# Row sums of the seven half products on POOL instead of VectorE

### What does this kernel compute?

```
def _gat_layer(x, W, a_src, a_dst, b, src, dst, n_nodes):
    h = x @ W
    e = leaky_relu((h @ a_src)[src] + (h @ a_dst)[dst], 0.2)
    w = exp(e - segment_max(e, dst)[dst])
    alpha = w / segment_sum(w, dst)[dst]
    return segment_sum(h[src] * alpha[:, None], dst) + b

xn = layernorm(x)
h  = relu(_gat_layer(xn, W1, ...))
x  = x + _gat_layer(h, W2, ...) + linear_attention(xn)   # 12 heads of 64
top = argmax(layernorm(x) @ Wg + bg)
x  = x + expert[top](layernorm(x))                       # 768 -> 384, gelu, 384 -> 768
```

### Which lines change?

The four row sums of each set are issued on POOL's queue in one function, in the same order and with the same waits, and are gone from VectorE's. In the first layer POOL runs them for batches 1 to 4, after it has waited for the stores that VectorE waited for before; in the second for batches 0 to 3, each ahead of that batch's two `rstd_last`.

```diff
-            def row_sums_dve(self, dve, b, i):
-                dve.wait_ge(self.y_rd, b * 3 + 3)
+            def row_sums_pool(self, pool, b, i):
+                pool.wait_ge(self.y_rd, b * 3 + 3)
                 if b:
-                    dve.wait_ge(self.o_mm, b * 2)
-                nc.vector.tensor_tensor(self.S1, self.A21, self.A22, ALU.add).then_inc(self.s_ready, 1)
-                dve.wait_ge(self.s_ready, i * 4 + 1)
-                nc.vector.tensor_tensor(self.S2, self.S1, self.A11, ALU.subtract).then_inc(self.s_ready, 1)
-
-            def more_row_sums_dve(self, dve, i):
-                nc.vector.tensor_tensor(self.S3, self.A11, self.A21, ALU.subtract).then_inc(self.s_ready, 1)
-                dve.wait_ge(self.p_mm, i * 6 + 2)
-                nc.vector.tensor_tensor(self.S2, self.A12, self.S2, ALU.subtract).then_inc(self.s_ready, 1)
+                    pool.wait_ge(self.o_mm, b * 2)
+                nc.gpsimd.tensor_tensor(self.S1, self.A21, self.A22, ALU.add).then_inc(self.s_ready, 1)
+                pool.wait_ge(self.s_ready, i * 4 + 1)
+                nc.gpsimd.tensor_tensor(self.S2, self.S1, self.A11, ALU.subtract).then_inc(self.s_ready, 1)
+                nc.gpsimd.tensor_tensor(self.S3, self.A11, self.A21, ALU.subtract).then_inc(self.s_ready, 1)
+                pool.wait_ge(self.p_mm, i * 6 + 2)
+                nc.gpsimd.tensor_tensor(self.S2, self.A12, self.S2, ALU.subtract).then_inc(self.s_ready, 1)
...
                 nc.gpsimd.memset(kvb, 0.0).then_inc(kv_z, 1)
+                for g in range(1, 3):
+                    pool.wait_ge(mT_st[g], 16 * MT_GROUP.count(g))
+                for b in range(1, B):
+                    g1.row_sums_pool(pool, b, b - 1)
                 pool.wait_ge(g1.y_mm, 3 * B)
...
-                for t in range(2 * FULL):
-                    rstd_last(t)
+                for b in range(FULL):
+                    g2.row_sums_pool(pool, b, b)
+                    for u in range(2):
+                        rstd_last(2 * b + u)
...
                 for b in range(B):
-                    if b:
-                        g1.row_sums_dve(dve, b, b - 1)
                     if b + 1 < B:
...
-                    if b:
-                        g1.more_row_sums_dve(dve, b - 1)
                     g1.invert_dve(dve, b)
...
                 for b in range(B - 1):
-                    g2.row_sums_dve(dve, b, b)
                     if b:
                         place(b - 1, 3)
-                    g2.more_row_sums_dve(dve, b)
                     g2.second_part_dve(dve, b)
```

### What did one profiled run look like?

One profiled execution on the slowest core, in us unless ns is written; L12 is line 12 of the kernel. 1 busy time (PEld: TensorE's weight loads), 2 busy tenths in 40 slices (PEclk: granted clock), 3 DMA queues, 4 the chain that ended last, 5 costly groups with the idle time before them and its releaser, 6 DMA issues.

```text
span 959.8 us, 11240 instructions
## 1 busy us (share of the span) xinstructions
PE 925.7 (96%) x4266; PEld 651.5 (68%) x4266; DVE 587.0 (61%) x1022; ACT 209.8 (22%) x354; POOL 69.4 (7%) x118
## 2 busy tenths in 40 slices
PE   7998999999899999999999999999999999999995
PEld 7665666666555677878778655587877878666663
DVE  2779865663688695655744465465888877662222
ACT  4100132222244323312221101111302111021120
POOL 1110000000000000000000010000000000323231
PEclk9999999999999999999999999999999999999999
DMA  9993400000410231000000299340220219924330
GB/s 292 353 263 99 1 2 1 1 1 2 163 60 33 86 132 52 30 34 1 33 0 33 65 332 353 116 148 16 81 98 1 98 33 331 354 82 133 118 131 31
DMA packets 42884, 100.59 MB, mean 105 GB/s; under 512 B 8004, under 2 KB 18745, under 8 KB 42576
## 3 DMA queue, kind: packets, MB, share of 16 engines
q1 hardware_dynamic: 31360, 63.25, 21.1%
q0 software_dynamic: 4688, 20.87, 6.4%
q10 hardware_dynamic: 6784, 15.75, 4.4%
HBM read 76.59 MB, written 30.15 MB: 111 GB/s over the span
## 4 chain that ended last, share of the span: by engine, by line
PE 66%; DVE 4%; DMA 1%; ACT 1%; issue 1%; POOL 0%; DVEq 0%; ACTq 0%; POOLq 0%
PE ps L942 27%; PE ps L1004 11%; PE ps L144 11%; PE ps L2101 5%; PE ps L2079 5%; PE ps L960 3%; PE ps L2063 1%; PE ps L1948 1%; DMA cc_d<-mem 1%; ACT mem L885 1%; DVE mem L897 1%; DMA mem<-cc_d 0%; DMA mem<-xl_d,mem 0%; PE ps L1934 0%; DVE mem L1546 0%
## 5 line engine op out<-in xcount | busy, mean ns | idle before, releaser
L144 PE MATMUL ps<-mem 128*125 128x384 f32 (+1 forms) x960 | 322.4, 487 | 4.6 <-DVE mem L1660 2.0
L942 PE MATMUL ps<-mem 125*128 125x250 f32 x1200 | 256.6, 374 | 2.0 <-DVE mem L1660 1.1
L144 PEld LDWEIGHTS ps<-mem 128*125 128x125 f32 x960 | 174.6, 187 | 121.9 <-issue 6.6
L942 PEld LDWEIGHTS ps<-mem 125*128 125x128 f32 x1200 | 226.6, 189 | 29.8 <-DVE mem L1660 1.7
L1004 PE MATMUL ps<-mem 128*125 128x384 f32 x336 | 112.0, 488 | 0.0
L1004 PEld LDWEIGHTS ps<-mem 128*125 128x125 f32 x336 | 61.8, 187 | 43.9 <-issue 3.0
L885 ACT ACTIVATE mem<-mem,es 125x250 f32<-125x250 f32 x100 | 42.7, 492 | 165.1 <-DVE mem L897 69.0
L2101 PE MATMUL ps<-mem 128*128 x156 | 53.5, 493 | 1.7 <-DVE mem L1848 1.0
L2079 PE MATMUL ps<-mem 128*128 x156 | 52.4, 485 | 0.0
L456 DVE TENSOR_TENSOR mem<-mem 128x2560 f16<-128x2560 f16 (+1 forms) x50 | 50.9, 1081 | 0.0
L911 DVE TENSOR_REDUCE z_part<-mem 125x250 f32<-125x2500 f32 x10 | 45.8, 4577 | 0.1
(11 more groups left out here) (247 smaller groups left out, 886.9 us busy)
## 6 DMA issues: line engine op xcount, KB each, us to landing
mem<-L_ffn_W SPq DMA_DIRECT2D x8, 1152.0 KB, 12.5
mem<-L_gnn_W SPq DMA_DIRECT2D x3, 2304.0 KB, 20.8
x_d<-mem ACTq DMA_DIRECT2D x10, 384.0 KB, 2.3
xa_d<-mem ACTq DMA_DIRECT2D x10, 384.0 KB, 5.8
mem<-x_d POOLq DMA_DIRECT2D x5, 768.0 KB, 9.7
mem<-xa_d SPq DMA_DIRECT2D x10, 384.0 KB, 4.0
mT_d<-mem SPq DMA_DIRECT2D x10, 375.0 KB, 2.6
mem<-mT_d SPq DMA_DIRECT2D x10, 375.0 KB, 7.2
```

The lines of the kernel that those rows point to most:

```text
L144: last = nc.tensor.matmul(ps[:R, bank + a, 0:HALF + a * more], lhs[:, k, :], w[:, k, a * HALF:(a + 1) * HALF + a * more], start=(k == 0), ...
L942: last = nc.tensor.matmul(ps[:, n, k % 2 * 2 * R:(k % 2 + 1) * 2 * R], x_all[:R, j, k * P:(k + 1) * P], att[:R, j, :], start=(j == 0), sto ...
```

### How fast was the old version?

| | before |
|---|---|
| median of 3 runs | 960.14 us |
| the profiled execution | 961.56 us, span 959.8 us |
| granted TensorE clock | 0.998 of full speed |
| PE (matmul) busy | 925.7 us, 96% |
| VectorE (DVE) busy | 587.0 us, 61% |
| ScalarE (ACT) busy | 209.8 us, 22% |
| POOL busy | 69.4 us, 7% |
| the four row sums (L985, L987, L990, L992) on VectorE, 8 sets | 17.5 us in all |
| chain that ended last | PE 66%, DVE 4%, all others under 2% each |

### What did the forecast say?

TensorE was taken as the bound, busy 96%. S2 1.0 us later on POOL, less 0.25 us margin, stalls TensorE 0.75 us in each of eight sets: 6.0 us, giving 966.5 us, range 961.5 to 973.5.

### Did it help?

The kernel now needs 1.4% more time.

The change makes the kernel slower: 975.33 us (median of 4 runs, 971.0 to 976.8) against 960.26 us for the kernel before in the same comparison, a ratio of 1.014 with a 95% interval of 1.0118 to 1.0161. The forecast direction, slower, held; the 15 us lie above the forecast 6 us, and 975.33 us lies above the range, which ended at 973.5 us.

The account below looks back on a forecast made before the run.

Parts of the forecast that it names:

- The forecast direction, slower: Whole kernel: predicted slower with chance 0.76, against 0.20 for same and 0.04 for faster.
- TensorE is the bound: Where the change acts, TensorE is busy 96% of the span; VectorE, at 61%, already waits for it.
- VectorE's relief: Sums leaving VectorE: 2.2 us per set, 17.6 us in all, but no TensorE wait found that ends sooner.
- S3 and the second S2 have room: The other two sums of each set: wanted several us later, so being late on POOL costs nothing.
- the plain price: S1 and S2 at 1.05 us each on POOL against 0.55: TensorE stalls 0.75 us per set, 6.0 us in all.
- a margin of 0.25 us: Ahead of product 2: mean delay of S2 that costs nothing, about 0.4 us in layer one, nearly none in two.
- the step that gave S1 one price on POOL in all eight sets: Both layers: the same 1.05 us per POOL operation everywhere, so eight equal stalls of 0.75 us make 6.0 us.
- a possible saving only: VectorE free 2.2 us sooner per set for attention product and expert bookkeeping: saves a little, about 959 us; faster had 0.04.
- Its upper end, 973.5 us: Top of the predicted range, below the 20 us cost at the upper bound for POOL's operations, which was held unlikely.

### Why was the prediction right in sign and too small?

- **Main cause.** The kernel is 15 us slower (975.33 against 960.26 us) because S2, the sum of blocks that TensorE needs for the second of a batch's seven half products, comes later from POOL. There are eight such sets of products, four per layer, and TensorE waits 10.5 us for S2 in them, where before it did not wait. In three of the first layer's sets the wait is 2.38 us, because VectorE's attention product for the next batch holds POOL up while POOL makes S1, from which S2 is made. Of the 14.8 us by which the eight sets grew in the trace, 5.3 us are POOL's plain price, 6.2 us this holding up, and 3.4 us a lower TensorE clock after two of the three long waits. With S1 and S2 alone put back on VectorE the kernel took 961.75 us, the time of before within the noise (ratio 1.0011, 0.9998 to 1.0024).
- **Right: TensorE is the bound and VectorE's relief is worth nothing.** VectorE's busy time fell from 587.0 to 573.0 us. TensorE's waits for VectorE ahead of the aggregation stayed at 1.1 and 0.9 us, and with half of the sums off VectorE's queue and none of them in TensorE's way the time was no better than before (961.75 us).
- **Right: S3 and the second S2 have room.** These other two sums were said to be wanted several us later. With only these two on POOL, S3 took 3.31 us in the first layer beside the attention product, and TensorE did not wait.
- **Right in size, partly by luck: the plain price.** The forecast had two operations of 1.05 us on POOL in place of 0.55 us on VectorE, so S2 1.0 us later, and a margin of 0.25 us before TensorE notices: 0.75 us per set, 6.0 us in all. On POOL a sum takes 0.85 to 0.95 us when nothing is in its way, so S2 is only 0.7 to 0.8 us later. But the margin was smaller too: such a set grew by 0.56 us in the first layer, which leaves 0.2 us or less where 0.4 was read, and by 0.72 to 0.84 us in the second, which leaves none. The two errors offset each other, and the plain price came to 5.3 us. The Trainium skill, "GPSIMD Engine Reference", section "Performance versus the Vector engine", gives 4497 ns for an addition of 2048 columns; scaled to 375 columns that would be 0.82 us, an estimate from that page. The rows lie a little above it.
- **Wrong: the step that gave S1 one price on POOL in all eight sets.** The forecast added 8 x 0.75 us, and counted the work that VectorE would do in place of the sums as a possible saving only. Before, the two sums stood in VectorE's queue ahead of the attention product. With them gone the attention product starts when the aggregation ends, 0.58 us ahead of S1 in the second set, and runs 2.76 us, and S1 ends 0.71 us after it: 2.89 us instead of 0.85. When the attention product was made to start only after S2, S1 took 0.85 us in every first-layer set and the kernel 967.2 us. The same run shows the reverse: started behind a sum on POOL, the attention product took 3.40 us.
- **How the two engines clash.** With the attention product cut into five instructions, S1 took 1.40 us, the attention product 5.1 us in all, and the kernel 968.81 us; from the second piece on, the two engines took turns. So the loser waits for an instruction of the other engine to end, not for a share of a stream. The Trainium skill, "SBUF — State Buffer", section "Who interferes with whom", says this: a VectorE instruction with two SBUF inputs contends with a POOL instruction that reads SBUF, and whoever issues first shuts the other out. These runs agree, with 2.89, 3.40 and 1.40 us. That it takes two inputs from SBUF was not tried by a run of its own; one row fits it, a VectorE sum of one PSUM and one SBUF operand that ran beside a sum on POOL with neither taking longer (0.56 and 0.89 us).
- **Missed: the clock.** The forecast had no term for it. After the 2.38 us waits of sets 1 and 2 the granted clock averages 0.69 over the next 5.5 us; weight loads take 0.33 us instead of 0.19, and each set loses 1.7 us. With 1.9 us of unused matmuls put into the wait, the clock stayed at 1.00 in all three sets, each was 16.25 us long instead of up to 17.94, and the kernel took 971.97 us. In set 3 of the changed kernel the same wait left the clock at 1.00; why that one was spared was not tried, and one trace each does not exclude chance.
- **The range.** Its upper end, 973.5 us, stood for POOL's operations being slower by themselves; nothing in it stood for two engines that shut each other out, or for the clock.

### What carries over to other kernels?

When work moves from VectorE to POOL, look at which VectorE instruction comes next in its queue: it starts earlier, and it can hold up the POOL instruction until it ends, as this one did that reads two operands from SBUF. Move only the operations that nobody waits for soon, or order the long VectorE instruction behind the short POOL ones; here the first was worth 13.6 us (961.75 us) and the second 8.1 us (967.2 us) of the changed kernel's 975.33 us, and neither made it faster than before. Where TensorE is the bound, count also the lower clock that a wait such as the 2.38 us here can leave behind it.

### What was not expected of the hardware?

- The order of issue decided who paid: with the attention product first, S1 on POOL took 2.0 us longer; with the sums first, the attention product took 0.6 us longer and the second S2, which came behind it, 0.9 us.
- A wait of 2.38 us was followed by a stretch at the lower clock in two of three sets, at a cost of 1.7 us each, two thirds of what the wait itself added to the set (2.6 us).
- The first S1 on POOL, after 168 us without work there, began 0.56 us later than the first layer's others: with the attention product ordered behind S2, 1.07 us after product 1's start against 0.51. Every trace with S1 on POOL shows it (1.06 or 1.07 us); why is open.
